# Unread products on TensorE in the waits between the stages of a state-space and mixture-of-experts kernel

## What was changed

A new helper issues products of the identity with columns of the output weights into a bank that nothing reads before it is written again. Each is 128x128 by 512 columns in fp32. It is called at seven places of the layer; a wait for `td_done` is added ahead of the last pair's transposes. The expert block issues 24 products of the identity with itself (128 columns) ahead of the wait for its first gathered rows.

```diff
+                def keep_on(bank, count):
+
+                    for m in range(count):
+                        mm(bank, ident[:], wout[:, m % MI], start=True, stop=True)
+
+                tr_flat = ps_tr[:].rearrange("p k t -> p (k t)")
+
                 def project(i, kind, k, col, w):
                     out = take_bank(kind, i, k)[0:w, 0:2 * SEQ].rearrange("p (b t) -> p b t", b=2)
                     for t in range(KD):
                         mm(out[:, :, 0:BLK], win[:, t, col:col + w], xnt[:, t].rearrange("p (b t) -> p b t", b=2),
                            start=t == 0, stop=t == KD - 1)
+                    if (i, kind, k) == (0, "bc", 0):
+                        keep_on(tr_flat, 16)
                     if (kind, k) == ("bc", 0):
                         pe.wait_ge(gat_z, i * 32 + 32)
...
                     if pairs(i) and not pairs(n):
+                        keep_on(tr_flat, 6)
                         output(i, 0)
...
                                 mm(counts_before, ones_b[:], macc[:], start=True, stop=True).then_inc(before_pe, 1)
+                                keep_on(tr_flat, 3)
                             one_hots(r)
...
                     if listed_early(r) and pairs(i):
                         places(r)
+                    if n == PAIRS:
+                        keep_on(tr_flat, 9)
+                    if n == 0:
+                        keep_on(ps_q[:], 28)
+                    if n == PAIRS - 1:
+                        pe.wait_ge(td_done, PAIRS)
                     if pairs(n):
                         for k in range(N_XT):
                             x_transposes(n, k)
+                            if n == PAIRS - 1 and k >= 3:
+                                keep_on(tr_flat, (2, 2, 5)[k - 3])
                     if pairs(n + 1):
                         project_bc(n + 1)
                     if listed_early(r) and not pairs(i):
+                        keep_on(tr_flat, 20)
                         places(r)
...
                 pe.wait_ge(made, 2)
+                for _ in range(24):
+                    mm(ps_y[:, 0, 0:P], ident[:], ident[:], start=True, stop=True)
                 pe.wait_ge(gathered[0], 16)
```

## What the kernel has to compute

```python
h = tok(A, B, x, log_dt, 512)                           # 16 x 64 x 512, Krylov rows
h = concatenate([h, softmax(table)[x_txt]], axis=1)     # 16 x 192 x 512
h = h + attn(layernorm(h), W_in, conv_w, ..., W_out)    # projection, convolution, state recurrence, gate, output
h = h + ffn(layernorm(h), gate_weight, gate_up_proj, down_proj, similarity)

# ffn: router, then every token through the experts that it was given
probs = softmax(x @ gate_weight.T); top 8 of 32; the last 4 may be rerouted to one of the first 4 by similarity
gu = x @ wgu.T; g, u = split(gu, 2); y = y + (silu(g) * u) @ wd.T * cw[:, None]     # for each expert
```

## Baseline

| what | value |
|---|---|
| time, median of 3 runs | 1600.22 us (1600.05 to 1604.57) |
| profiled execution, its own time | 1603.71 us |
| its span | 1602.0 us, mean granted TensorE clock 0.941 |
| TensorE busy | 1434.1 us (90%) |
| granted clock, 320 to 330 us, 360 to 370 us | 0.50, 0.50 |
| granted clock, 850 to 860 us, 860 to 870 us, 870 to 880 us | 0.50, 0.50, 0.50 |
| granted clock, 910 to 980 us | 0.50 in each 10 us |
| granted clock, 440 to 680 us, and 990 to 1020 us | 1.00 |

### Profiler output for the unedited kernel

The page is one execution under the profiler, slowest core; times in us unless marked ns, Lnnn a source line. Parts: engine busy times, 40 slices in busy tenths (PEclk is TensorE's granted clock), DMA queues, the critical chain, the costliest instruction groups (busy, mean ns, idle before and its releaser), DMA issues. The chain is left out here.

```text
span 1602.0 us, 41714 instructions
## 1 busy us (share of the span) xinstructions
PE 1434.1 (90%) x13963; PEld 1006.2 (63%) x13964; DVE 956.0 (60%) x2616; ACT 715.4 (45%) x1658; POOL 904.1 (56%) x1065
## 2 busy tenths in 40 slices
PE   7899989767999999999998816999999999999997
PEld 6888888365685766757574413655656666565564
DVE  7786866256579898898886582433434333333443
ACT  3444444055858768586681112323333333333332
POOL 7777876011222778787777663454555555545554
PEclk9999999876999999999995757999999999999999
DMA  7021000261453533635331105777677677777765
GB/s 246 4 76 43 4 17 4 62 217 65 121 159 101 167 107 116 161 91 156 95 87 42 40 14 175 166 176 185 133 190 169 165 172 164 178 183 162 169 111 94
DMA packets 103380, 191.67 MB, mean 120 GB/s; under 512 B 37880, under 2 KB 57632, under 8 KB 98513
## 3 DMA queue, kind: packets, MB, share of 16 engines
q0 software_dynamic: 36224, 88.24, 25.6%
q1 hardware_dynamic: 67024, 101.61, 21.2%
HBM read 139.97 MB, written 49.83 MB: 118 GB/s over the span
## 5 line engine op out<-in xcount | busy, mean ns | idle before, releaser
L2140 POOL DMA_INDIRECT out_h<-moe_yy,moe_idx_s x121 | 190.8, 1577 | 261.4 <-DVE moe_idx_s L2200 120.2
L2278 PE MATMUL moe_ps_gu<-moe_wgu,moe_xt 128*128 x960 | 333.3, 491 | 0.0
L2278 PEld LDWEIGHTS moe_ps_gu<-moe_wgu,moe_xt 128*128 128x128 f32 x960 | 174.1, 191 | 97.1 <-issue 1.8
L1266 POOL DMA_INDIRECT scratch_slots<-lay_toki,lay_slot x168 | 194.8, 1159 | 49.9 <-issue 49.9
L2178 ACT ACTIVATE moe_sl<-moe_ps_gu 128x192 f32<-128x192 f32 x120 | 39.6, 330 | 364.4 <-PE moe_ps_gu L2278 364.4
L1704 DVE SCALAR_TENSOR_TENSOR lay_xa<-lay_ring,head_cw,lay_xa 128x378 f32<-128x378 f32 (+5 forms) x240 | 133.3, 604 | 69.0 <-ACT lay_xa L1331 67.1
L1551 PE MATMUL lay_ring<-head_wout,lay_yb 128*128 128x512 f32 x384 | 171.3, 600 | 3.5 <-POOL lay_yb L1238 3.3
L1467 PE MATMUL lay_ring<-lay_xnt,win_sb 128*128 128x128 f32 (+2 forms) x1152 | 162.0, 286 | 0.9 <-ACT lay_xnt L1363 0.7
L437 PE MATMUL tok_ps<-tok_w 64*64 64x128 f32 (+6 forms) x2304 | 152.3, 282 | 11.4 <-issue 5.1
L2134 POOL DMA_INDIRECT moe_xg<-scratch_xg,moe_idx_g x123 | 130.6, 1062 | 44.9 <-issue 27.5
L590 DVE COPY tok_w<-tok_ps 64x256 f32<-64x256 f32 x320 | 135.2, 423 | 33.9 <-PE tok_ps L449 20.7
(11 more groups left out here) (355 smaller groups left out, 2846.5 us busy)
## 6 DMA issues: line engine op xcount, KB each, us to landing
lay_m<-scratch_cum SPq DMA_DIRECT2D x16, 1536.0 KB, 8.6
moe_wgu<-in_wgu SPq DMA_DIRECT2D x32, 768.0 KB, 5.7
moe_wd<-in_wd SPq DMA_DIRECT2D x32, 384.0 KB, 7.6
out_h<-lay_hres SPq DMA_DIRECT2D x48, 128.0 KB
scratch_xg<-lay_x SPq DMA_DIRECT2D x48, 128.0 KB
win_sb<-in_win SPq DMA_DIRECT2D x1, 4384.0 KB, 15.1
lay_m<-scratch_cum SPq DMA_DIRECT2D x16, 256.0 KB, 12.2
scratch_slots<-lay_toki,lay_slot POOLq DMA_INDIRECT x168
```

Of the source, the lines that this page charges most:

```text
L1266: pool.indirect_dma_start(out=a["slots"], out_offset=bass.IndirectOffsetOnAxis(ap=slot[i % 2][:, j, k:k + 1], axis=0), in_=toki[i % 2][:, ...
L2140: pool.indirect_dma_start(out=a["out"], out_offset=bass.IndirectOffsetOnAxis(ap=idx_s[n][:, 0:1], axis=0), in_=yy[n][:], in_offset=None, b ...
L2278: last = mm(ps_gu[b][:], xt[b][:, t], wgu[:, bass.ds(r * KD + t, 1)].rearrange("p o n -> p (o n)"), start=t == 0, stop=t == KD - 1)
```

## Forecast, written ahead of the run

TensorE was taken to bound pairs and experts, but to wait at three seams where its clock falls. Gains of 2.5 + 3 + 2 + 3.3 = 10.8 us gave 1589.4 us, range 1581 to 1597 us.

## Timing with the edit

Run time went up by 1.1%.

The change made the kernel slower: 1620.21 us (median of 4 runs, 1616.50 to 1620.50) against 1602.39 us for the kernel before beside it (median of 4), a ratio of 1.0107 with a 95% interval of 1.0082 to 1.0133 (the ratio of the two medians is 1.0111). The profiled execution took 1616.50 us, with a span of 1614.8 us; it is the fastest of the four. The mean granted clock rose from 0.941 to 0.975 and TensorE's busy time from 1434.1 to 1493.6 us. The clock was won, and the time was lost.

What follows compares the result with a forecast made beforehand.

Steps and rivals of the forecast that it cites:

- the length of a product: Unread products at the seams: each taken to need 0.44 us at the output stage, twice that at the lower clock.
- The sentence on the slower side: Products start at low clock and overrun: twenty 17 us in 11, sixteen 14 us in 7.60; 1607 us, slower chance 0.05.
- Opening, forecast 2.5 us won: Layer's start: projections and transposes behind two waits run at the upper clock, less a possible overrun; 2.5 us won together.
- Last pair, forecast 3 us: Before output: faster state products remove GpSimd's 1.70 us wait and part of the 1.27 us behind it; 3 us.
- Router's tail, forecast 2 us won: Router's end: slow work speeds up, though GpSimd's scatters go on beside it to 954.5 us; 2 us won.
- Experts, forecast 3.3 us: First expert tile: eight products at the upper clock win 2.6 us, transposes about 0.7 us, straight to the end; 3.3 us.
- the 10.8 us of the forecast: Whole kernel: the gains expected at the four places summed, 2.5 + 3 + 2 + 3.3 us, giving 1589.4 us.

## Looking back

### Why the prediction was wrong

**The main cause of the loss.** The unread products outlast the waits that they were put into, and real work on the path starts later. At the opening 16 products took 16.04 us in a wait of 7.60 us and 28 more took 24.20 us in a wait of 13.49 us; at the router's end 20 took 17.33 us in a wait of 11.06 us, while VectorE sat 6.14 us over finished marks. With every count halved the ratio to the kernel before was 0.9998, and with every product of the layer cut to 256 columns and none taken away 1.0001, against 1.0107 for the whole change. With the opening's products alone it was 1.0045, with those of the last pair and the router's tail alone 1.0051, and with twenty of the latter cut to ten 1.0005.

**The step that failed: the length of a product.** The prediction took 0.44 us for a product of 512 columns, from the output stage, and so let sixteen or twenty of them fit, but for a microsecond. This is that stage's row in the kernel before:

```profile
820.55 7.03 PE L1551 MATMUL lay_ring<-head_wout,lay_yb 128*128 128x512 f32 x16
```

It counts 16 records, but its loop issues eight products: an fp32 product is two records. One takes 7.03 / 8 = 0.88 us, at the upper level. The sum should have had sixteen products at 14 us and twenty at 17.6 us. The Trainium skill, "FP8 and Floating Point Precision", section "TensorE Precision Notes", has true fp32 go through the array in four passes; 512 columns four times, each column taken as one tick of the 2.4 GHz level, make 0.85 us, an estimate from that page. The 0.88 us of this trace agrees with it.

**The sentence on the slower side.** It had the products overrun because the clock would be low when they start: twenty in 17 us, sixteen in 14 us, 1607 us in all. The lengths came out almost so, 17.33 and 16.04 us, by luck: half the cost of a product, doubled for the lower clock, gives the cost at the upper one, and the twenty ran at the upper level throughout. Of these two blocks only the sixteen began at the lower level. So the outcome was named, with another cause, and given a chance of 0.05 while the product was costed at half.

**Opening, forecast 2.5 us won: nothing won, some 6 us lost.** Faster projections are not on the path there. With the counts halved they all ran at the upper level, and the transposes behind them still started 49.84 us after the layer's first product, against 49.69 us. What sets them is a chain that begins at the first gathered rows: step sizes, cumulative sums written to memory and read back, ScalarE's decays and activations. ScalarE then waited 2.30 us for those sums, against 0.30 us. From the first gathered rows to these decays it was 25.02 us before and 24.46 us with halved counts, though the projections between them ran faster, so about half a microsecond was to be won there. The overrun moved those rows from 11.35 to 18.97 us after the layer's first product, and the chain behind them with it; then the 28 products held the transposes back for 8.57 us more, so that they began 65.14 us after the first product. About 6 us were left at the step columns of the second pair (88.13 to 94.05 us), since the state products then ran at the upper level, with one wait of 0.86 us. The kernels without products at the opening needed 86.17 to 88.13 us for that stretch, so the loss is 6 to 8 us; no run tells the share of the 16 from that of the 28.

**Last pair, forecast 3 us: mechanism right, size off.** GpSimd's scatters do hold the second gate back: the state products and the router's products among them took 16.6 us instead of 28.5 us, and little of it reached the output. The forecast added a wait of 1.70 us ahead of GpSimd's first gate and one of 1.27 us behind it. The first fell to 0.50 us, and to none with halved counts. The second, for VectorE's lists, stayed at 1.27 and 1.28 us, so the 3 us were at most 1.7:

```profile
872.19 0.23 POOL L1251 TENSOR_TENSOR lay_slotf<-lay_posk,lay_hif 128x24 f32<-128x24 f32 x1 [1.27 <-DVE head_tokf L1884]
```

(This is GpSimd's row behind the first gate in the kernel after.) Output began 37.7 to 38.3 us after the pair's transposes in the kernels with products there, and 39.4 us without: 1.1 to 1.7 us were won. TensorE then waited for GpSimd, for 6.00 us behind six unread products and for 10.92 us behind three, and the clock fell in that wait, to 0.50. So the output stage's first sixteen records, 9.01 us before, took 9.27 and 10.16 us, and 8.59 to 8.88 us in the three other kernels with products there; without, they took 8.98 to 9.75 us.

**Router's tail, forecast 2 us won: 7 us lost.** From the counts of earlier marks to the last places it was 16.73 us and became 24.02 us. Three products ahead of the one-hots took 5.13 us, partly at the lower level, where TensorE had waited 2.34 us, and moved the one-hots back by 2.46 us; the rest, 4.8 us, came behind them, with the twenty. With ten instead of twenty, the additions of the last pair and the tail alone needed 17.59 us, so nothing was won there either.

**Experts, forecast 3.3 us: seen in the trace, not in the time.** From the first expert transposes to the second tile it was 9.94 us, and 6.74 us with the 24 products. But these run for 7.00 us and hold the transposes back: from the gather's issue to the transposes it was 3.55 us before and 5.01 us after. Counted from that issue to the second tile it was 13.49 us before and 11.75 us after, so 1.7 us were won; kernels without these products needed 12.02 to 13.49 us. By themselves they gave a ratio of 0.9994 (0.9969 to 1.0018), an interval too wide for a gain of this size; what follows in the same program took 608.4 to 620.3 us from one profiled execution to the next. Twelve products kept nothing: the granted clock stood at 1.00 when they ended, was 0.50 again behind waits of 1.48 and 1.19 us, and the first tile took 5.32 us. The Trainium skill, "TensorE: Matmul & The Clock Gate", section "HAM oscillation — how this bites in real kernels", tells of work that starts at the lower clock after each wait for a transfer; the first tile of the kernel before agrees with it, 5.33 us behind the 25.27 us wait for the gather, against 2.83 us where the 24 products left no such wait. With twelve, the transposes right behind the 1.48 us wait for the gather still ran near the upper level (0.66 us, against 0.60 and 1.09 us), and only the tile behind the second wait ran at the lower.

**What stays open.** The spans of the two profiled executions differ by 12.8 us. Of these, 3.7 us lie ahead of the layer's first product, a start that came anywhere from 316.7 to 322.2 us in the eight kernels; 5.9 are the opening's, 7.3 the router's tail's, -1.1 the last pair's, -1.7 the experts' from the gather on, and -1.2 lie elsewhere. So the seams show about 10 us, and the ratio says 13.1 to 21.3 us. The rest isn't located; part of it is that the profiled execution was the fastest of the four, by 3.6 us. The whole loss goes away with the length, as the two kernels with half the length show. Whether some count would have won the 10.8 us of the forecast wasn't tried; none of the six kernels was measurably faster than before.

### What to carry to other kernels

Size a filler by measured time per issued call and not per record of the profile, and check it against the wait at the clock that it will run at: here one that overran on the path delayed what stood behind it by as much, and one that ended 1.48 us early left waits in which the clock fell again. A higher granted clock is not a gain in itself; before paying for it, follow the chain from the wait and see whether the engine's speed ends it, or another engine's transfer.

### What the runs showed of the hardware

In the traces read here a stretch of state products kept the level that it began at, as long as no wait broke it. Before, TensorE was busy for 10.00 of 10 us from 850 to 860 us and again from 860 to 870 us, at a granted clock of 0.50 throughout; after, in stretches as busy with the same products, it stayed at 1.00 (860 to 872 us), and a row of four records took 0.55 us instead of 0.91. What differed was the level at which they began: before, waits of up to 2.38 us stood ahead of them, and after, unread products.

The kernel's executions spread more than its small changes: 19 runs of the kernel before took 1591.59 to 1613.11 us.
